# Splitting the Q and K projections on GpSimd instead of ScalarE and VectorE

### What does this kernel compute?

```python
qkv = inputs @ W_qkv
q = qkv[..., :Q_DIM].reshape(B, S, NUM_Q_HEADS, HEAD_DIM).transpose(0, 2, 1, 3)
k = qkv[..., Q_DIM:Q_DIM + KV_DIM].reshape(B, S, NUM_HEADS, HEAD_DIM).transpose(0, 2, 1, 3)
...
scores = jnp.einsum('bhqd,bhkd->bhqk', q, k) / math.sqrt(HEAD_DIM)
scores = scores + bias[None]
...
attn = jax.nn.softmax(scores, axis=-1)
out = jnp.einsum('bhqk,bhkd->bhqd', attn, v)
```

### Which lines change?

The kernel after has three float32 buffers (`stage`). ScalarE copies each projection out of PSUM into one of them, unrounded. The rounded half and the remainder are then made from that buffer: by VectorE for the first two projections of a layer, by GpSimd for all others, one behind the normalization of each of tiles 0 to 3. TensorE's waits for a free PSUM half wait for ScalarE's copy alone; the scores still wait for the remainder. The probability buffers are cut to the widest tile that each one holds.

```diff
+        self.stage = [sb(f"stage{k}", [P, 512]) for k in range(3)]
-        self.prob = [[sb(f"prob{h}{i}", [P, SEQ]) for i in range(4)] for h in range(2)]
+        self.prob = [[sb(f"prob{h}{i}", [P, (5 + i) * P]) for i in range(4)] for h in range(2)]
...
+        late = {0: (0, 2), 1: (0, 3), 2: (1, 0), 3: (1, 1)}
         for e in range(self.n):
             p = (e + 14) // (BATCH * QT)
             if e % (BATCH * QT) == 2 and 2 <= p < self.pairs:
                 self.pool_weights(pool, p)
             norm(e)
+            if e % QT in late:
+                ahead, m = late[e % QT]
+                if e // QT + ahead < self.units:
+                    self.split(pool, e // QT + ahead, m)
...
+    def split(self, eng, u, m):
+
+        r = self.split_count(u, m)
+        hi, lo = self.split_of(u, m)
+        wait(eng, self.taken, r + 1)
+        eng.tensor_copy(hi[:], self.stage[r % 3][:]).then_inc(self.split_hi, 1)
+        wait(eng, self.split_hi, r + 1)
+        eng.tensor_tensor(lo[:], self.stage[r % 3][:], hi[:].bitcast(F32), ALU.subtract).then_inc(self.split_lo, 1)
...
-            if half == 0:
-                wait(pe, self.split_lo, self.split_count(u, m) - 2 + 1)
-            elif u > 0:
+            if half == 1 and u > 0:
                 wait(pe, self.maxed, 2 * (QT * u - 1) + m % 2 + 1)
             else:
-                wait(pe, self.split_lo, self.split_count(u, m) - 2 + 1)
+                wait(pe, self.taken, self.split_count(u, m) - 2 + 1)
...
         def project(u, m):
-            wait(act, self.projects, self.split_count(u, m) + 1)
-            nc.scalar.activation(self.split_of(u, m)[0][:], core.S[m % 2][:, 512:1024], ACT.Copy)\
-                .then_inc(self.split_hi, 1)
+            r = self.split_count(u, m)
+            wait(act, self.projects, r + 1)
+            wait(act, self.split_lo, r - 2)
+            nc.scalar.activation(self.stage[r % 3][:], core.S[m % 2][:, 512:1024], ACT.Copy).then_inc(self.taken, 1)
...
-        def project(u, m):
-            hi, lo = self.split_of(u, m)
-            wait(dve, self.split_hi, self.split_count(u, m) + 1)
-            nc.vector.tensor_tensor(lo[:], core.S[m % 2][:, 512:1024], hi[:].bitcast(F32), ALU.subtract)\
-                .then_inc(self.split_lo, 1)
...
         for m in range(2):
-            project(0, m)
+            self.split(dve, 0, m)
         for s in self.steps():
             if 0 <= s - 2 < n:
                 recip(s - 2)
-            for pj in self.projected(s - 1)[:1]:
-                project(*pj)
...
-            for pj in self.projected(s - 1)[1:]:
-                project(*pj)
```

More of the change, by code:

```diff
@@ L240, in __init__ @@
         self.projects = sem("projected")
+        self.taken = sem("taken")
         self.split_hi = sem("split_hi")
@@ L481, in scores @@
                         if t == 4 and c == 1 and h == 0 and u + 1 < self.units:
-                            wait(pe, self.split_lo, self.split_count(u + 1, 1) + 1)
+                            wait(pe, self.taken, self.split_count(u + 1, 1) + 1)
                     rows = slice(h * D, (h + 1) * D)
@@ L494, in wait_spare @@
             elif u < self.units:
-                wait(pe, self.split_lo, self.split_count(u, 1 + t) + 1)
+                wait(pe, self.taken, self.split_count(u, 1 + t) + 1)
         def turn(e, c):
```

### Where does the old version spend its time?

How to read it: one execution, slowest core, us unless ns; L and a number is a source line. 1 busy time by engine, 2 the same in 40 slices (tenths; PEclk the granted TensorE clock), 3 DMA queues, 4 the chain that set the end, 5 groups by cost and what they waited for, 6 DMA issues and landing times. The chain is left out here.

```text
span 1428.4 us, 39322 instructions
## 1 busy us (share of the span) xinstructions
PE 1405.8 (98%) x14538; PEld 972.8 (68%) x14538; DVE 1120.5 (78%) x3005; ACT 1074.2 (75%) x2625; POOL 638.0 (45%) x920
## 2 busy tenths in 40 slices
PE   8999999999999999999999999998999999999998
PEld 7666766766666666766666676676667667666666
DVE  6777887887887887887887887767878778878875
ACT  5877777777777777777777777767777777777775
POOL 2344544544544544544444444443445445444442
PEclk9999999999999999999999999999999999999998
DMA  2000000000000000000000000100000000000001
GB/s 56 21 2 7 7 2 7 8 2 7 8 2 8 5 4 7 5 5 8 2 7 7 2 4 2 29 0 5 2 7 8 2 7 8 2 7 4 2 2 31
DMA packets 19581, 11.05 MB, mean 8 GB/s; under 512 B 7864, under 2 KB 19136, under 8 KB 19392
## 3 DMA queue, kind: packets, MB, share of 16 engines
q1 hardware_dynamic: 19392, 8.53, 2.2%
HBM read 7.48 MB, written 1.05 MB: 6 GB/s over the span
## 5 line engine op out<-in xcount | busy, mean ns | idle before, releaser
L407 POOL TENSOR_SCALAR a_prob<-a_prob,a_recip 128x128 f32<-128x128 f32 (+7 forms) x768 | 567.3, 752 | 699.8 <-DVE a_recip L688 698.8
L590 ACT ACTIVATE a_prob<-a_prob,a_neg_max 128x128 f32<-128x128 f32 (+7 forms) x768 | 595.2, 775 | 141.9 <-DVE a_neg_max L668 135.8
L668 DVE CUSTOM_DVE_ANT_0 a_prob<-scores,att_rel 128x128 f32<-128x128 f32 (+7 forms) x768 | 550.1, 754 | 119.7 <-PE scores L484 119.4
L528 PE MATMUL O<-a_PT,att_V 128*64 128x512 f32 (+3 forms) x2304 | 433.8, 498 | 0.0
L511 PEld LDWEIGHTS TP<-ident,a_prob 64*128 64x128 f32 x4040 | 249.2, 138 | 135.3 <-issue 127.8
L511 PE MATMUL TP<-ident,a_prob 64*128 64x64 f32 x4040 | 308.2, 230 | 0.9 <-POOL a_prob L407 0.7
L484 PE MATMUL scores<-a_Kh,a_Qh 64*128 64x512 f32 (+3 forms) x1152 | 287.2, 393 | 4.6 <-DVE a_Ql L656 2.8
L599 ACT ACTIVATE a_PT<-TP 128x128 f32<-128x128 f32 (+3 forms) x382 | 187.2, 490 | 104.6 <-PE TP L511 51.7
L484 PE MATMUL scores<-a_Kl,a_Qh 64*128 64x512 f32 (+3 forms) x1152 | 256.9, 345 | 0.0
L484 PE MATMUL scores<-a_Kh,a_Ql 64*128 64x512 f32 (+3 forms) x1152 | 251.9, 344 | 0.0
L528 PEld LDWEIGHTS O<-a_PT,att_V 128*64 128x64 f32 x2304 | 140.3, 136 | 161.4 <-issue 114.6
(11 more groups left out here) (125 smaller groups left out, 1613.4 us busy)
## 6 DMA issues: line engine op xcount, KB each, us to landing
x<-L_attn_inputs SPq DMA_DIRECT2D x4, 256.0 KB, 4.8
att_raw<-L_attn_W_qkv SPq DMA_DIRECT2D x16, 64.0 KB, 2.6
att_raw<-L_attn_W_qkv SPq DMA_DIRECT2D x32, 32.0 KB, 1.9
att_w_o<-L_attn_W_out SPq DMA_DIRECT2D x16, 64.0 KB, 2.0
out<-x SPq DMA_DIRECT2D x1, 1024.0 KB, 5.1
a_wv<-L_attn_W_qkv SPq DMA_DIRECT2D x1, 512.0 KB, 5.8
a_wv<-L_attn_Wv SPq DMA_DIRECT2D x1, 512.0 KB, 3.5
att_raw<-L_attn_Wq SPq DMA_DIRECT2D x8, 64.0 KB, 2.0
```

The costliest lines, as they stand in the source:

```text
L407: nc.gpsimd.tensor_scalar(p, p, self.recip[:, h, e % 4:e % 4 + 1], 0.0, ALU.mult, ALU.add)\
L528: mm = nc.tensor.matmul(core.O[h * D:(h + 1) * D, lo:512], self.V[:, b * QT + k, j * D:(j + 1) * D], self.PT[g][:, h, k, lo:512], start=(k ...
L590: nc.scalar.activation(p[:, 0:nk], p[:, 0:nk], ACT.Exp, bias=self.neg_max[:, h, e % 4:e % 4 + 1], scale=-1.0, accum_out=self.row_sum[:, h, ...
L668: nc.vector.tensor_tensor_reduce(out=self.prob[h][s % 4][:, 0:nk], in0=core.S[h][:, 0:nk], in1=self.rel[:, SEQ - nk:SEQ], scale=-slope / 8 ...
```

### How fast was the old version?

| | before |
|---|---|
| launches timed, median | 1428.88 us |
| profiled execution | 1430.22 us |
| its span | 1428.4 us |
| TensorE matmuls busy (PE) | 1405.8 us, 98% |
| VectorE busy (DVE) | 1120.5 us, 78% |
| ScalarE busy (ACT) | 1074.2 us, 75% |
| GpSimd busy (POOL) | 638.0 us, 45% |
| granted TensorE clock, mean | 0.996 of full speed |
| remainders on VectorE (L656), K and Q | 96 and 96 of 128x512, median 0.670 and 0.686 us |

### What was predicted before the run?

The prediction took TensorE to bound the kernel; 12 us for the second split and some 10 us for the weights, with gains and head losses about equal, were summed to +23 us, giving 1452 us (range 1435 to 1465).

### What happened to the run time?

The edit cost 1.2% of the run time.

The kernel after takes 1445.02 us (median of 4 runs, from 1444.18 to 1445.96), the kernel before in the same comparison 1429.42 us (1427.43 to 1430.24). The ratio is 1.0115, with a 95% interval from 1.0103 to 1.0127: 15.6 us slower by the medians. The span of the profiled execution grew from 1428.4 to 1442.6 us.

The account below looks back on a forecast made before the run.

Parts of the forecast that it names:

- forecast of a slowdown: Whole kernel: slower, 1452 us predicted with 1435 to 1465 as the range; chance of slower 0.84.
- TensorE sets the time: Attention units: TensorE is busy in all 27.00 us of a unit, while VectorE has 5.3 us to spare.
- 1 to 3 us of gain: Whole kernel: gain from four remainders per unit taken off VectorE and PSUM halves freed earlier, 1 to 3 us.
- reciprocals that come earlier on a lighter VectorE: Units: second split and weights finish just ahead of TensorE, ending at 1425 us; chance of faster 0.06.
- 0.7 us in 14 units: Units with weights: tile 2's normalization ends after the last head's transposes begin; with 6 other units some 10 us.
- its weights aren't scaled first and take less time: Second layer's units: preparing the next pair's weights takes less than the first layer's 1.93 us, so little loss in 6 units.
- 0.25 us in every one of 48 units for the split behind tile 1: Each unit: GpSimd's second late split ends near 723.7, stalling tile 4's scores about 0.25 us, 12 us in all.
- 3.0 us, rounded up from 0.94 and 2.0: GpSimd behind tile 1: normalization 0.94 us from 720.68, then the split 2.0 us with gaps, ending near 723.7.
- more than a tenth ahead of the matmul: Tile 4's scores: they begin at 723.58, with their weight load still earlier; no size given.
- the heads of the layers taken as a wash: Head of each loop: VectorE's two operations per projection lose about as much as the gain of 1 to 3 us.
- 12 and 10 us: Units: 12 us from the split behind tile 1 in 48 units, some 10 us from the weights; sum +23 us.

### Why the forecast of a slowdown was right, and what was wrong in its sum

**Main cause.** The kernel became 15.6 us slower (1429.42 to 1445.02 us) because work that had been off the critical path on VectorE became latency in front of TensorE, on an engine that works through its list in order. It is lost at two kinds of places. One is the 14 units of the first layer in which GpSimd prepares weights (a unit is one pair of heads and one batch entry, eight query tiles): with the weights moved from ahead of tile 2 to ahead of tile 5, and nothing else changed, the kernel took 1438.69 us, 6.3 us less. The other is the start of each layer, where most of the loss is TensorE's clock at half behind a longer wait: with, beside the weights, the first unit's four splits given back to ScalarE and VectorE, the kernel took 1433.27 us, another 5.4 us less. What then remains, 0.23% (0.12 to 0.35) over the kernel before, is by its profile 1.4 us in the 44 steady units and 1.5 us in the two last ones.

**Right: TensorE sets the time, and relief of VectorE is worth nothing here.** TensorE was busy in all 27.00 us of a unit before. VectorE lost 98 us of work, and in no stretch of attention units did any kernel made from the change gain more than 0.06 us on the kernel before. The forecast's 1 to 3 us of gain weren't there. Nor did the way come about that the forecast named for a faster kernel, reciprocals that come earlier on a lighter VectorE: tile 1's normalization, which the reciprocal releases, starts 2.90 us ahead of tile 4's scores before (720.68 and 723.58) and after (729.17 and 732.07).

**Right in mechanism, too large: the weights.** The forecast had the split and the weights push tile 2's normalization behind TensorE's transposes, 0.7 us in 14 units, with a little from the others 10 us. The trace shows just this wait, and moving the weights takes it away, but it is worth 0.44 us a unit, 6.2 us. The scores of tile 5, which follow the transposes, do begin 0.72 us later behind those of tile 4 (707.85 - 704.57 against 726.14 - 723.58); but before, the second head's began 0.33 us after the first's (726.47), and after, the two begin almost together, so that 0.47 us are left at the end of the unit. The second layer has no such loss (0.2 us in 14 units): its weights aren't scaled first and take less time, as forecast.

**Wrong: 0.25 us in every one of 48 units for the split behind tile 1.** The forecast let it end near 723.7 us, when the scores of tile 4 wanted to start at 723.58 or a little sooner. It ends 0.05 us ahead of them: at 704.52 for scores at 704.57, at 732.02 for scores at 732.07. Units without weights became 0.03 us longer, 27.03 instead of 27.00, and this term is 1.0 us (0.77 us in 30 units of the first layer with the weights moved away, 0.24 us in 14 of the second) and not 12. The steps that failed are two. From the normalization's start to the split's end the forecast reckoned 3.0 us, rounded up from 0.94 and 2.0; the trace has 2.85 us, with starts 0.88 and 0.69 us apart and 1.28 us for the subtraction. And it put the weight load more than a tenth ahead of the matmul, whereas the load starts at 723.54 for a matmul at 723.58. Part of the first is that GpSimd's recorded lengths were added: the normalization recorded from 701.67 for 0.94 us ends at 702.61, but the next operation starts at 702.55. The Trainium skill says in Perfetto Trace Analysis, under GPSIMD Engine Instruction, that the spans of that engine's instructions don't compose and that one should time them "by the start-to-start spacing of consecutive instructions"; the overlap of 0.06 us agrees. So less than two tenths of a microsecond on a chain of 3 us, and one in the weight load, decided the largest term of the sum.

**Wrong: the heads of the layers taken as a wash.** The forecast set a loss of 1 to 3 us there against a gain of the same size. By when the same reciprocals of VectorE come in the two traces, the two heads cost 3.3 and 4.7 us. Three things stand in that:

- VectorE's two more operations lengthen TensorE's idle time ahead of the first scores from 1.41 to 2.24 us at each head, 0.8 us each. Put alone into the kernel before, such a delay cost as much in the profile, with the clock at 1.00.
- GpSimd's split of the first unit's fourth projection holds up the scores of tile 4 at the first head by 1.40 us, 0.9 us net. In the kernel with only the first two splits given back, the chain of two normalizations and two splits runs from 45.75 to 51.23 us there, and before, TensorE began these scores at 49.82 us. At the second head of the kernel after this wait costs nothing.
- The rest, 1.5 us at the first head and 3.9 us at the second, is TensorE's granted clock: at half from 982 to 990 us in the kernel after, 1.00 throughout in the kernel before.

The waits hide one another: with the first two splits alone given back (1441.60 us), the second head still cost 2.7 us, since TensorE then came to tile 4 in time to wait 1.57 us for GpSimd, and the clock fell behind that. With all four splits of the first unit given back, both heads were as before, clock and time.

**In the last units,** which project nothing for a next one, TensorE comes to tile 4 sooner and waits for the same split: 0.8 us in each layer. The forecast missed this small term.

**Given back in the tail: 1.9 us.** The routing matmuls behind the attention ran at the low clock before (0.50 from 1416 to 1420 us) and took 1.5 us less after. Why the clock was higher there stays open; in the kernel with the weights moved and the first unit's splits given back nothing came back in the tail, and its clock was at 0.50 there again (1418 to 1426 us). The chain that ended last, before:

```profile
1417.72 3.23 PE scores L1275 x16
```

and after:

```profile
1433.32 1.76 PE scores L1280 x16
```

So that the forecast came within 8 us of the measured 15.6 is in part luck. Its terms, 12 and 10 us with nothing left at the heads, make 22 us; it wrote 23. By the profiles they are 15 us too large in the units, and 8 us at the heads and 1.6 us in the last units are missing; the tail and an earlier start (0.6 us) take 2.5 us off. The direction doesn't rest on luck: the waits for the weights and at the heads alone are 14 us.

**What stays open.** What makes the clock fall at a layer's head isn't settled. With the longer idle time of VectorE's two operations it fell at three of four heads in profiles where the change was in, and at neither of two in the kernel before with the same 2.23 and 2.24 us. Behind GpSimd's wait alone it fell at three of four. In the one kernel from the change in which both waits are gone the clock stayed at 1.00 at both heads; what decides a single case was not found. The launches of a kernel differ in it too: of ten launches of the kernel before with only VectorE's delay put in, four took 1433.18 to 1435.94 us at a mean granted clock of 0.991 to 0.994, and six 1430.78 to 1431.89 us at 0.995 or 0.996.

### What carries over to other kernels?

When work moves from an engine with slack to another with slack, count the latency and not the load: GpSimd ended at 68% busy, yet lost time where a split and the weights stood back to back ahead of a result that TensorE wants, and a change of order alone brought 6.2 of the 15.6 us back. Look at the first and last turn of a pipeline separately, since what fits the steady turn (27.03 us instead of 27.00) can miss in the first, and there a wait can cost the clock as well (5.4 of the 8.0 us at the heads). And a result that lies within a tenth of a microsecond of its deadline is not a term of a sum to multiply by 48; give it a range from zero.

### What was not expected of the hardware?

A pause of TensorE can cost more than its length: at the second layer's head the idle time grew by 0.83 us, and the kernel lost 4.7 us there, with the granted clock at 0.50 in windows in which TensorE was busy all of the time (982 to 986 us, 988 to 990 us). The Trainium skill, in TensorE: Matmul & The Clock Gate, under What's actually happening, puts it so: "the default state is throttled, and activity releases the throttle"; the return to 1.00 from 992 us on, behind windows full of work, agrees, and the profile of the kernel before with the same pause put in, where the clock stayed at 1.00, shows that one pause is not enough to forecast it.

GpSimd takes 1.28 us for a 128x512 subtraction that VectorE does in 0.69 us in the same kernel, both from SBUF, and 0.61 us for the copy that takes VectorE 0.43 us. The Trainium skill's GPSIMD Engine Reference, under Engine selection, has operations with two inputs about twice as slow on GpSimd; the subtraction, 1.9 times as long, agrees.
